# Biases added by VectorE, counts spread by a product and y computed with nodes on the partitions, in a two-layer graph network kernel

## The diff under test

- x1 = sums @ w0 + bias + x: the product of a row of ones with the bias row is left out; VectorE adds the bias, spread over the partitions, to x beforehand (`net0`).
- The sums of edge_attr lie as attributes x nodes, with the counts in row 96. Before, they were transposed, divided by the counts per partition, and the means transposed back and copied. Now one product with a matrix whose last row is ones (`cnt_row`) puts the count of each node into all 96 partitions, and VectorE multiplies the sums as they lie by 1/count (`aT`).
- y: before, features x nodes, then bias b4 on ScalarE, then a transpose. Now z3 is the stationary operand, the product gives nodes x features at once, and VectorE adds b4 to x1 beforehand. The last stage of `net` is gone.
- ScalarE waits for `s_agg` before it overwrites the copied sums, which VectorE now reads.

```diff
@@ -169,8 +169,8 @@
         group_f = sb("group_f", [P, G])
         group0_f = sb("group0_f", [P, G])
         rank_col = sb("rank_col", [P, NT])
-        ones1 = sb("ones1", [1, P])
-        bias_row = sb("bias_row", [1, D])
+        cnt_row = sb("cnt_row", [FC, FE])
+        bias_bc = sb("bias_bc", [P, D])
         table = sb("table", [P, P])
         lists8 = sb("lists8", [P, 8])
         w0 = sb("w0", [D, D])
...
@@ -184,7 +184,7 @@
         b1 = sb("b1", [P, MH])
         b2 = sb("b2", [P, MH])
         b3 = sb("b3", [P, MH])
-        b4 = sb("b4", [P, 1])
+        b4_bc = sb("b4_bc", [P, D])
         ba = sb("ba", [P, 1])
 
         src_st = sb("src_st", [P, NST * J], i32)
...
@@ -294,16 +294,14 @@
         x1_t = sb("x1_t", [TN, D])
         h_t = sb("h_t", [TN, D])
         hT = sb("hT", [D, TN])
-        cnt1 = sb("cnt1", [TN, 1])
-        rcnt = sb("rcnt", [TN, 1])
-        agg_t = sb("agg_t", [TN, FE])
+        cnt1 = sb("cnt1", [FE, TN])
+        rcnt = sb("rcnt", [FE, TN])
         aT = sb("aT", [FE, TN])
         z1 = sb("z1", [P, MH, TN])
         z2 = sb("z2", [P, MH, TN])
         att = sb("att", [P, TN])
         h2 = sb("h2", [P, MH, TN])
         z3 = sb("z3", [P, MH, TN])
-        yT = sb("yT", [P, TN])
         y_t = sb("y_t", [TN, D])
 
 
...
@@ -742,7 +739,7 @@
             pe.wait_ge(s_alp, J)
             pe.wait_ge(s_over, 17)
             nc.tensor.matmul(N0[0:1, 0:P], worst[:, :], ident[:, :], start=True, stop=True).then_inc(s_worst, 1)
-            pe.wait_ge(s_wab, MH + 3)
+            pe.wait_ge(s_wab, MH + 4)
             pe.wait_ge(s_wts, 16 * N_WTS)
 
             def window_b(s, q, par):
...
@@ -791,16 +788,16 @@
                 if stage == 0:
                     pe.wait_ge(s_emit, t + 1)
                     pe.wait_ge(s_y, t + 1)
-                    nc.tensor.matmul(N0[0:TN, 0:D], acc_t[:, :], w0[:, :], start=True, stop=False)
-                    nc.tensor.matmul(N0[0:TN, 0:D], ones1[0:1, 0:TN], bias_row[:, :], start=False, stop=True)
-                    nc.tensor.transpose(N0[0:TN, 384:384 + FC], accb_t[:, :], ident[0:FC, 0:FC]).then_inc(s_accp, 1)
+                    nc.tensor.matmul(N0[0:TN, 0:D], acc_t[:, :], w0[:, :], start=True, stop=True)
+
+                    nc.tensor.matmul(N0[0:FE, 384:384 + TN], cnt_row[:, :], accb_t[:, :], start=True, stop=True
+                                     ).then_inc(s_accp, 1)
                 if stage == 1:
                     pe.wait_ge(s_h1, t + 1)
                     pe.wait_ge(s_agg, 3 * (t + 1))
-                    nc.tensor.transpose(N0[:, 128:128 + TN], h_t[:, :], ident[0:TN, 0:TN])
-                    nc.tensor.transpose(N0[0:FE, 256:256 + TN], agg_t[:, :], ident[0:TN, 0:TN]).then_inc(s_tp, 1)
+                    nc.tensor.transpose(N0[:, 128:128 + TN], h_t[:, :], ident[0:TN, 0:TN]).then_inc(s_tp, 1)
                 if stage == 2:
-                    pe.wait_ge(s_tT, 2 * (t + 1))
+                    pe.wait_ge(s_tT, t + 1)
                     for m in range(MH):
                         col = slice(m * P, (m + 1) * P)
                         nc.tensor.matmul(N1[:, m * P:m * P + TN], w1x[:, col], hT[:, :], start=True, stop=False)
...
@@ -831,14 +828,11 @@
                 if stage == 6:
                     pe.wait_ge(s_z3, MH * (t + 1))
                     for c in range(MH):
-                        last = nc.tensor.matmul(N1[:, 0:TN], w4[:, c, :], z3[:, c, :],
+                        last = nc.tensor.matmul(N1[0:TN, 0:D], z3[:, c, :], w4[:, c, :],
                                                 start=c == 0, stop=c == MH - 1)
-                    last.then_inc(s_yp, 1)
-                if stage == 7:
-                    pe.wait_ge(s_yT, t + 1)
-                    nc.tensor.transpose(N0[0:TN, 0:D], yT[:, :], ident[:, :]).then_inc(s_yt, 1)
-
-            EARLY, LATE = {2: 2, 3: 4, 4: 6}, {0: 0, 1: 1, 2: 3, 3: 5, 4: 7}
+                    last.then_inc(s_yt, 1)
+
+            EARLY, LATE = {2: 2, 3: 4, 4: 6}, {0: 0, 1: 1, 2: 3, 3: 5}
 
             def superblock(s, i, v, with_net):
                 r = i % PER
...
@@ -853,7 +847,7 @@
                         pick(v, r, q)
                         if q:
                             scatter(s, q - 1, 1 - par, r, v)
-                    if with_net:
+                    if with_net and q in LATE:
                         net(s - 3, LATE[q])
                 if PAT[r] == "P":
                     scatter(s, Q - 1, (i + Q - 1) % 2, r, v)
...
@@ -1108,7 +1102,6 @@
                 if part == 2:
                     act.wait_ge(s_tp, t + 1)
                     nc.scalar.activation(hT[:, :], N0[:, 128:128 + TN], ACT.Copy).then_inc(s_tT, 1)
-                    nc.scalar.activation(aT[:, :], N0[0:FE, 256:256 + TN], ACT.Copy).then_inc(s_tT, 1)
                     act.wait_ge(s_z1p, t + 1)
                     for m in range(MH):
                         nc.scalar.activation(z1[:, m, :], N1[:, m * P:m * P + TN], ACT.Relu, bias=b1[:, m:m + 1]
...
@@ -1125,8 +1118,6 @@
                     for m in range(MH):
                         nc.scalar.activation(z3[:, m, :], N0[:, m * P:m * P + TN], ACT.Relu, bias=b3[:, m:m + 1]
                                              ).then_inc(s_z3, 1)
-                    act.wait_ge(s_yp, t + 1)
-                    nc.scalar.activation(yT[:, :], N1[:, 0:TN], ACT.Identity, bias=b4[:, :]).then_inc(s_yT, 1)
 
             def frame(s, i, v, emit, carry=True, flushed=True):
 
...
@@ -1141,6 +1132,8 @@
                 if emit:
                     t = s - 3
                     act.wait_ge(s_accp, t + 1)
+                    if not (isinstance(s, int) and s == 3):
+                        act.wait_ge(s_agg, 3 * t)
                     nc.scalar.activation(acc_t[:, :], sla[1 - r][:, 0:TN], ACT.Copy)
                     nc.scalar.activation(accb_t[:, :], slb[1 - r][0:FC, 0:TN], ACT.Copy).then_inc(s_emit, 1)
                 if carry:
...
@@ -1410,7 +1403,9 @@
             dve.wait_ge(s_wts, 16 * N_WTS)
             for c in range(MH):
                 nc.vector.tensor_copy(wab[:, c, :], wa[:, c:c + 1].to_broadcast([P, P])).then_inc(s_wab, 1)
-            nc.vector.memset(ones1[:, :], 1.0).then_inc(s_wab, 1)
+            nc.vector.memset(cnt_row[:, :], 0.0).then_inc(s_wab, 1)
+            dve.wait_ge(s_wab, MH + 3)
+            nc.vector.memset(cnt_row[FE:FC, :], 1.0).then_inc(s_wab, 1)
 
             sort(2)
             sort(3)
...
@@ -1538,12 +1533,15 @@
                 nc.vector.tensor_tensor(sla[b][:, ds(base, wide)], sla[b][:, ds(base, wide)], SK[:, 0:wide], ALU.add
                                         ).then_inc(s_aflush, 1)
 
+            def net0(t):
+                dve.wait_ge(s_x, t * 16 + 16)
+                nc.vector.tensor_tensor(x_t[:, :], x_t[:, :], bias_bc[0:TN, :], ALU.add).then_inc(s_xb, 1)
+
             def net1(t):
-                dve.wait_ge(s_x, t * 16 + 16)
+                dve.wait_ge(s_xb, 2 * t + 1)
                 dve.wait_ge(s_accp, t + 2)
                 nc.vector.tensor_tensor(x1_t[:, :], N0[0:TN, 0:D], x_t[:, :], ALU.add).then_inc(s_x1, 1)
-                nc.vector.tensor_scalar(cnt1[:, :], N0[0:TN, 384 + FE:384 + FC], 1.0, None, ALU.max
-                                        ).then_inc(s_agg, 1)
+                nc.vector.tensor_scalar(cnt1[:, :], N0[0:FE, 384:384 + TN], 1.0, None, ALU.max).then_inc(s_agg, 1)
                 dve.wait_ge(s_x1, t + 1)
                 nc.vector.bn_stats(bn6[0:TN, :], x1_t[:, :]).then_inc(s_nrm2, 1)
                 dve.wait_ge(s_agg, t * 3 + 1)
...
@@ -1554,8 +1552,7 @@
                 dve.wait_ge(s_nrm2, t * 5 + 2)
                 nc.vector.tensor_scalar(var_eps[:, :], mv[:, 1:2], EPS, None, ALU.add).then_inc(s_nrm2, 1)
                 dve.wait_ge(s_agg, t * 3 + 2)
-                nc.vector.tensor_scalar(agg_t[:, :], N0[0:TN, 384:384 + FE], rcnt[:, 0:1], None, ALU.mult
-                                        ).then_inc(s_agg, 1)
+                nc.vector.tensor_tensor(aT[:, :], accb_t[0:FE, :], rcnt[:, :], ALU.mult).then_inc(s_agg, 1)
                 dve.wait_ge(s_std2, t + 1)
                 nc.vector.reciprocal(rstd[:, :], std[:, :]).then_inc(s_nrm2, 1)
                 dve.wait_ge(s_nrm2, t * 5 + 4)
...
@@ -1567,10 +1564,13 @@
                 nc.vector.tensor_tensor(h2[:, :, :], z2[:, :, :], att[:, :].unsqueeze(1).to_broadcast([P, MH, TN]),
                                         ALU.mult).then_inc(s_h2, 1)
 
+                nc.vector.tensor_tensor(x1_t[:, :], x1_t[:, :], b4_bc[0:TN, :], ALU.add).then_inc(s_xb, 1)
+
             def net_y(t):
                 dve.wait_ge(s_yt, t + 1)
+                dve.wait_ge(s_xb, 2 * t + 2)
                 dve.wait_ge(s_out, t * 16 + 16)
-                nc.vector.tensor_tensor(y_t[:, :], N0[0:TN, 0:D], x1_t[:, :], ALU.add).then_inc(s_y, 1)
+                nc.vector.tensor_tensor(y_t[:, :], N1[0:TN, 0:D], x1_t[:, :], ALU.add).then_inc(s_y, 1)
 
             def superblock(s, i, v, after, with_net, with_y):
```

(12 more changed lines are left out.)

## The computation

```python
def _L0_gnn_ref(input, all_edge_type, src, dst, weight, alpha, bias):
    feats = input @ weight
    alp = tbl[all_edge_type] + tbl[t_et]
    out = jax.ops.segment_sum(feats[src] * alp, dst, num_segments=n)
    return out + bias

def _L1_gnn_ref(x, edge_index, edge_attr, ...):
    agg = scatter_mean(edge_attr, row, x.shape[0])     # sum / max(count, 1)
    h = jnp.concatenate([x, agg], axis=1)
    h = jax.nn.relu(h @ W1 + b1) @ W2 + b2
    h = h * jax.nn.sigmoid(h @ Wa + ba)
    h = jnp.concatenate([x, h], axis=1)
    return jax.nn.relu(h @ W3 + b3) @ W4 + b4

h = jnp.maximum(_layernorm(x), 0.0)
x = x + _L0_gnn_ref(h, edge_type_201, src, dst, weight, alpha, bias)
h = jnp.maximum(_layernorm(x), 0.0)
x = x + _L1_gnn_ref(h, edge_index, edge_attr_96, ...)
return x
```

## Baseline

| | |
|---|---|
| time, median of 3 | 5975.32 us (5975.11 to 5977.3) |
| profiled execution, own time | 5977.1 us |
| its span | 5975.3 us, 119514 instructions |
| PE / PEld busy | 4466.5 us (75%) / 4144.7 us (69%) |
| DVE busy | 4292.9 us (72%) |
| ACT busy | 1855.2 us (31%) |
| POOL busy | 4205.4 us (70%) |
| chain that ended last | PE 67%; DVE 10%; issue 4%; ACT 3%; POOL 2% |

### Its profile

The page is one execution under the profiler, slowest core; times in us unless marked ns, Lnnn a source line. Parts: engine busy times, 40 slices in busy tenths (PEclk is TensorE's granted clock), DMA queues, the critical chain, the costliest instruction groups (busy, mean ns, idle before and its releaser), DMA issues.

```text
span 5975.3 us, 119514 instructions
## 1 busy us (share of the span) xinstructions
PE 4466.5 (75%) x33449; PEld 4144.7 (69%) x33449; DVE 4292.9 (72%) x9612; ACT 1855.2 (31%) x4192; POOL 4205.4 (70%) x4047
## 2 busy tenths in 40 slices
PE   0000000028869999999999999999999999999998
PEld 0000000003329999999999999999999999999997
DVE  4999968975537677767677776767777777767774
ACT  3343323211112333333333333333333333333333
POOL 0688888887117777777777777777777777777774
PEclk9999999999979999999999999999999999999998
DMA  4222232245327777776777777676777768677773
GB/s 123 84 69 70 71 116 92 80 117 163 94 65 229 203 201 216 202 220 182 208 213 200 218 203 219 181 221 197 201 219 198 220 192 224 185 202 215 201 227 88
DMA packets 661133, 1020.24 MB, mean 171 GB/s; under 512 B 156178, under 2 KB 462608, under 8 KB 658303
## 3 DMA queue, kind: packets, MB, share of 16 engines
q1 hardware_dynamic: 477458, 753.56, 39.2%
q0 software_dynamic: 124800, 204.64, 16.8%
q10 hardware_dynamic: 58154, 53.66, 3.5%
HBM read 935.90 MB, written 72.96 MB: 169 GB/s over the span
## 4 chain that ended last, share of the span: by engine, by line
PE 67%; DVE 10%; issue 4%; ACT 3%; POOL 2%; ACTq 2%; DMA 1%; DVEq 0%; SPq 0%; POOLq 0%
PE bank L768 27%; PE bank L785 15%; PE bank L754 10%; PE bank L721 3%; PE bank L729 3%; DVE area L1340 3%; PE bank L827 2%; PE bank L814 2%; POOL area L672 2%; DVE area L1517 1%; DVE area L1339 1%; DVE area L1349 1%; DVE area L1347 1%; PE bank L807 1%; PE bank L806 1%
## 5 line engine op out<-in xcount | busy, mean ns | idle before, releaser
L672 POOL DMA_INDIRECT area<-in_edge_attr,idx_b x3125 | 3062.5, 980 | 1040.9 <-issue 894.1
L1517 DVE TENSOR_SCALAR area<-bank,rel_t,alp_t 128x224 f32<-128x224 f32 (+1 forms) x3125 | 1285.8, 477 | 743.4 <-PE bank L785 739.3
L768 PE MATMUL bank<-area 128*128 128x128 f32 x14476 | 1721.2, 278 | 3.6 <-DMA area<-h_d 3.5
L768 PEld LDWEIGHTS bank<-area 128*128 128x128 f32 x14476 | 1675.5, 194 | 6.2 <-DMA area<-h_d 3.9
L657 POOL DMA_INDIRECT area<-h_d,src_st x775 | 1105.5, 1426 | 416.8 <-issue 235.9
L785 PE MATMUL bank<-area 128*128 128x224 f32 (+1 forms) x6250 | 1162.2, 334 | 0.0
L785 PEld LDWEIGHTS bank<-area 128*128 128x128 f32 x6250 | 1039.5, 191 | 5.6
L754 PE MATMUL bank<-area 128*97 128x128 f32 x6250 | 805.2, 277 | 86.6 <-issue 46.3
L1496 DVE TENSOR_SCALAR area<-area,win_p 128x640 f32<-128x640 f32 (+1 forms) x1410 | 675.0, 534 | 212.0 <-PE bank L768 204.8
L754 PEld LDWEIGHTS bank<-area 128*97 128x97 f32 x6250 | 731.5, 168 | 94.7 <-issue 85.4
L696 PE MATMUL bank<-ident,area 125*128 125x125 f32 x25 | 6.1, 434 | 1053.3 <-DVE area L1387 1051.7
(11 more groups left out here) (162 smaller groups left out, 4500.7 us busy)
## 6 DMA issues: line engine op xcount, KB each, us to landing
area<-h_d SPq DMA_DIRECT2D x2162, 192.0 KB
area<-rows_d SPq DMA_DIRECT2D x470, 320.0 KB
area<-in_edge_attr,idx_b POOLq DMA_INDIRECT x3125
gat_d<-area SPq DMA_DIRECT2D x155, 320.0 KB, 2.4
area<-gat_d SPq DMA_DIRECT2D x155, 320.0 KB
area<-h_d SPq DMA_DIRECT2D x188, 256.0 KB
area<-sorted ACTq DMA_DIRECT2D x376, 50.0 KB
area<-h_d,src_st POOLq DMA_INDIRECT x775
```

The lines of the kernel that those rows point to most:

```text
L672: gp.indirect_dma_start(ring[:, j, 0:FE], None, edge_attr_96[:, :], bass.IndirectOffsetOnAxis(ap=idx_b[b][:, j:j + 1], axis=0)).then_inc(s ...
L768: last = nc.tensor.matmul(GB[half][:, kk * P:(kk + 1) * P], ohs[q % 2][:, at:at + P], hwin[q][:, at_win(q, k) + c, :], start=c == 0, stop= ...
L1517: last = nc.vector.tensor_scalar(ohd[par][:, k, 0:wide], IO[:, 0:wide], rel_t[b][:, j:j + 1], alp_t[b][:, j:j + 1], ALU.is_equal, ALU.mult)
```

## Expected

TensorE was taken to set the pace in the loop. Gains of 53 us (picked), 3 (staged) and 5 (last nets) sum to 61, less about 8 for gathers: 5922 us predicted, range 5902 to 5955.

## On the chip

The edit hardly moved the run time (-0.37%).

The changed kernel took 5952.65 us (median of 10 runs, 5944.93 to 5961.42) beside 5975.26 us of the kernel before (10 runs, 5967.86 to 5978.96): a ratio of 0.9963, 95% interval 0.9954 to 0.9971. It is faster by 22.6 us, less than half of the 53 us forecast, though inside the range.

What follows compares the result with a forecast made beforehand.

Steps and rivals of the forecast that it cites:

- superblocks 3 to 124, if no gather is waited for: Looped part: 53 us gain over 94 picked superblocks and 3 us over the 31 staged ones, before the deduction for gathers.
- of that lost to the gathers of edge_attr: GpSimd's gathers run nearly without a pause, waiting 4.3 us a round where the change takes 4.5; about 8 us taken off.
- the tail: Last three nets, nothing overlapping: y's copy and transpose and the bias product go, 1.6 us a net, 5 us gain.
- The rival about the waits at the loop's return: TensorE's ten unnamed waits of about 4.6 us at the window product may be for gathers, losing gains ahead; no chance given.
- The terms on TensorE in a picked superblock: Bias product gone 0.39 us, y's transpose 0.11, means' transpose 0.08, y's wider products 0.02 back: 0.56 us each.
- The transpose of the means: On TensorE in a picked superblock, its removal should give about 0.08 us, being as narrow as y's transpose.
- The counts' product: On TensorE in a picked superblock, it replaces a transpose of 0.22 us and was given the same time.
- The term on the staged superblocks: 31 staged superblocks lose two ScalarE copies, get two VectorE additions of about 0.28 us: 0.1 us gain each, 3 us.
- The strongest way to the slower side: VectorE's additions land on the chain in staged superblocks and slow the gathers too: 5990 us; slower overall was given 0.03.

## Review

### Why the prediction was wrong

The direction was right, but the gain was 22.6 us (5975.26 to 5952.65 us) where 53 were forecast. Between the two profiled executions, 5975.3 and 5952.0 us, it lies like this (superblocks are counted from their product with acc_t):

| part | forecast gain | measured gain |
|---|---|---|
| up to superblock 3 | 0 | -11.2 |
| superblocks 3 to 124, if no gather is waited for | 56 | 54.6 |
| of that lost to the gathers of edge_attr | -8 | -23.5 |
| the tail, behind superblock 124 | 5 | 3.3 |

The 54.6 us are measured with 4 of every 5 gathers in both kernels (3991.6 to 3937.0 us). With all gathers that stretch gave 31.1 us (4013.7 to 3982.6), which leaves 23.5 lost.

**The main cause is the gathers of edge_attr: the forecast took 8 us off its gain for them, and they took about 23.** By the times of whole kernels, the change gave 49.6 us with 4 of 5 gathers (5959.18 to 5909.6 us; by the ratios 44) and 22.6 with all, so 22 to 27 us were lost. A round of eight superblocks takes 262.30 us instead of the 260.96 that it takes with 4 of 5 gathers, most of it in the step through the loop's return (26.43 us instead of 25.67) and in the one behind it; and one step at the end of the loop takes 29.96 us instead of 20.45.

The step of the prediction that failed is how it sized this term. In 3600 us GpSimd waited 58.4 us for TensorE, 4.3 us a round, and it set 4.5 us of gain a round against that. Its own terms come to 3.6 us a round (six picked superblocks of 0.56, two staged ones of 0.1), less than the 4.3, and with 4 of 5 gathers the change did give 3.8 (264.74 to 260.96 us). Yet with all gathers only 2.6 came through (264.88 to 262.30), and GpSimd still waited 27.4 us for TensorE. So the average wait of GpSimd was no measure of what could be had: a staged step takes TensorE 20.6 us and a picked one 36.6, while each superblock's gathers take 32.5, which would explain how TensorE waits for gathers around the staged superblocks while GpSimd waits for TensorE elsewhere.

That the 56 us came out so near is in part luck. With 4 of 5 gathers the staged superblock in the middle of a round lost 0.54 us (19.96 to 20.50), where 0.1 of gain was forecast, and the step through the loop's return gained 0.77 (26.44 to 25.67), as an unexplained wait of TensorE there shrank from 4.6 to 3.9 us.

This is the chain of the changed kernel at a loop's return (start us, us, what); it runs through GpSimd's gathers and their landing to TensorE:

```profile
4141.35 0.94 POOL area L669
4142.29 0.30 issue
4142.60 5.54 DMA area<-in_edge_attr,idx_b
4148.14 0.14 issue
4148.27 1.32 PE bank L751 x10
...
4155.96 4.42 DMA area<-in_edge_attr,idx_b
4160.38 0.14 issue
```

A gather holds GpSimd for 0.94 us and the next starts 1.25 us after it. 25 of them and the start of the next list take 32.5 us a superblock in both kernels, GpSimd's waits for TensorE left out (mean over superblocks 20 to 109). TensorE's round had 264.88 over 8, 33.1 us a superblock, before the change, and has 260.96 over 8, 32.6 us, after it when 4 of 5 gathers run. The gathers had under a fiftieth to spare before, and after the change next to nothing. The runs do not separate GpSimd's pace from the time that a gather takes to land: with fewer gathers both have more room. The Trainium skill says on the page Perfetto Trace Analysis, section DMA Instruction — SWDGE (GPSIMD), that the profile's end of such an instruction is the end of making its descriptors and not the landing of the data. The trace agrees: the rows give 0.94 us to the instruction and 4.42 to 5.54 us from its start to the landing, 0.14 us before the product that used it. Whoever takes the 0.94 us for the gather thinks it done 3.5 us or more too early.

**Where the lost time shows at its plainest** is the step out of the loop. TensorE does not run through the loop's return there, so no wait of another kind hides one for gathers, and a staged superblock, done in 20.6 us while its gathers take 32.5, uses up the lead of the gathers. In the changed kernel TensorE stands twice (timeline of its matmuls: start us, us, engine, line, what, idle before it and its releaser):

```profile
5723.48 2.42 PE L751 MATMUL bank<-area 128*97 128x128 f32 x10 [2.44 <-DMA area<-in_edge_attr,idx_b]
...
5730.52 2.42 PE L751 MATMUL bank<-area 128*97 128x128 f32 x10 [2.83 <-DMA area<-in_edge_attr,idx_b]
5732.73 5.53 PE L765 MATMUL bank<-area 128*128 128x128 f32 x32
```

The kernel before had one wait of 0.98 us in that place:

```profile
5750.27 1.30 PE L754 MATMUL bank<-area 128*97 128x128 f32 x10 [0.98 <-DMA area<-in_edge_attr,idx_b]
5751.41 3.74 PE L768 MATMUL bank<-area 128*128 128x128 f32 x32
```

The waits cost more than their length: the first products after them run slower, 2.42 us for ten where they take 1.30 here, and 5.53 us for 32 where they take 3.74. The clock granted to TensorE was 0.50 of full speed, the level of 1.2 GHz, from 5723.4 to 5726.0 us and from 5730.5 to 5732.7, and 1.00, that of 2.4 GHz, from 5726.4 to 5727.7 and from 5738.4 to 5740.0.

**The rival about the waits at the loop's return was false.** The prediction held it possible that TensorE's ten waits of 4.6 us each at the window product, which the profile puts to nothing, were waits for gathers. With a fifth fewer gathers GpSimd waited 824.7 us for TensorE, and 12 such waits of about 4.5 us were still there. They are something else, once a loop's return; what, no run shows. In the changed kernel 25 waits at this product, 59.8 us, are put to the landing of gathers, but that sum is not what the gathers cost: 14 of the 25, about 3.7 us each, stand at the loop's return, where TensorE stood 3.9 us each time with 4 of 5 gathers and no wait for any. A round of the kernel before took 264.88 us with all gathers and 264.74 with 4 of 5, so what they caught up under that wait cost nothing. Nor is it a fixed one: in the kernels with 4 of 5 gathers it took 4.6 us before the change, 3.9 after it, and 3.0 with the part of the counts undone.

**The terms on TensorE in a picked superblock** came to 0.56 us and measured 0.64 (37.21 to 36.57). The terms were near the rows as well. The transpose of the means was to save 0.08 us and took 0.09 on the chain. The counts' product, taken as dear as the transpose in its place (0.22 us), took 0.17. With the part of the counts undone a picked superblock took the same 36.56 us, and the transpose of the sums took 0.09 us there, no longer 0.22 as behind the bias product. So the part of the counts gained TensorE nothing: its product costs 0.17 us where two transposes of 0.09 do the same, and the whole 0.64 us is due to the bias and y.

**The term on the staged superblocks had the wrong sign.** They were to gain 0.1 us each, and the ones in a round's middle lost 0.60 (19.97 to 20.57 us in the staged step). The prediction counted VectorE's two new additions and forgot that the counts, 100x1 before, became 96x100. Timelines of a staged superblock, first before the change, then after (start us, us, engine, line, what, idle before it and its releaser):

```profile
4053.09 0.15 DVE L1545 TENSOR_SCALAR cnt<-bank 100x1 f32<-100x1 f32 x1
4053.21 0.29 DVE L1548 BATCH_NORM_STATS2 bn<-x_t 100x6 f32<-100x128 f32 x1
4053.42 0.15 DVE L1550 RECIPROCAL rcnt<-cnt 100x1 f32<-100x1 f32 x1
4053.61 0.18 DVE L1553 BATCH_NORM_AGGREGATE mv<-bn 100x2 f32<-100x6 f32 x1
...
4055.52 0.30 PE L800 MATMUL bank<-ident,h_t 100*128 100x100 f32 x1 [0.57 <-ACT h_t L1104]
```

```profile
4044.19 0.25 DVE L1544 TENSOR_SCALAR cnt<-bank 96x100 f32<-96x100 f32 x1
4044.36 0.28 DVE L1546 BATCH_NORM_STATS2 bn<-x_t 100x6 f32<-100x128 f32 x1
4044.56 0.76 DVE L1548 RECIPROCAL rcnt<-cnt 96x100 f32<-96x100 f32 x1
4045.24 0.12 DVE L1551 BATCH_NORM_AGGREGATE mv<-bn 100x2 f32<-100x6 f32 x1
...
4046.83 0.30 PE L798 MATMUL bank<-ident,h_t 100*128 100x100 f32 x1 [1.42 <-ACT h_t L1098]
```

The reciprocal took 0.15 us and takes 0.76, between two steps of the norm that h_t waits for, and TensorE's wait for h_t grew from 0.57 to 1.42 us. About half of that growth is the reciprocal's: h_t's transpose began 3.77 us after the product with acc_t before, 4.19 us in the changed kernel, and 3.72 with the part of the counts undone, where the wait was 1.04 us. The other half is the bias product's time, which TensorE now spends waiting, so that in a staged superblock its removal gains nothing. The page VectorE: DVE Perf Modes of the Trainium skill, section First, the fixed hardware budget, says that VectorE's reciprocal is an iterative division with a repeat count of 8. The trace agrees in that it is the dear one: on the same 96x100 elements the maximum took 0.25 us and the reciprocal 0.76. With the counts as before, and biases and y as changed, the staged step was 20.16 us instead of 20.50 (4 of 5 gathers in both). It was 19.96 before the change, so 0.34 us of the loss are the counts' and 0.20 lie with the biases and y; VectorE's two additions of 0.28 us are the likely cause of these, which no run tried alone. The kernel with the counts undone was 19 us faster (5890.68 beside 5909.6 us; by the ratios 24). From 2000 to 5600 us its waits for h_t were 10.7 us shorter (39.7 to 29.0) and its unexplained waits at the loop's return 12.1 us shorter (51.0 to 38.9), so about half of those 19 us is shown to be the reciprocal's, and the cause of the other half is open. With all gathers the same undoing gave 2 us by the medians (5950.52 beside 5952.65), within the spread of the runs: the part of the counts costs time, and the gathers hide most of it.

To move the reciprocal behind the norm didn't help: TensorE's wait for h_t fell to 0.98 us, a new one of 0.89 us for the next one-hot matrices came, and the kernel took 5973.14 us. In a staged superblock TensorE waits for VectorE in both places: less work on it helped (the counts undone), another order of it did not.

**The tail** was to give 5 us and gave 3.3: after the product of superblock 124 it took 73.4 us (5901.9 to 5975.3) and takes 70.1 (5881.9 to 5952.0). A net without overlap takes 17.36 us where it took 18.75 (5954.73 less 5935.98), 1.39 us less where 1.6 were taken; the wide reciprocal is in this chain as well, and with the part of the counts undone the tail took 69.2 us.

**The start** (the superblocks begin at about 1780 us, not at 1900) had no term, and it is the second largest miss between the profiled executions. There the first product of the superblocks began at 1792.1 us in the changed kernel and at 1779.7 before, 12.4 us later. 8.6 us of it are there at the first operation that needs dst (119.18 and 127.73 us): SyncE's load of the src columns held its queue for 57.22 us instead of 49.40. In the traces of five further kernels with the changed loads that first product began at 1782.6 to 1789.7 us, in one with the loads as before at 1779.1. All six with the changed loads are 3 us or more behind the two without. So a few of the 12.4 us may belong to the two biases that are now loaded into all partitions, and the rest varies from run to run. This was not tried.

The strongest way to the slower side, the additions of VectorE slowing the gathers and the staged superblocks to 5990 us, named half of it: the staged superblocks did get slower, but the gathers' pace didn't change (each still starts 1.25 us after the last, and a superblock's take 32.5 us in both kernels).

### What to carry to other kernels

An engine off the chain still has a pace: set its time per unit of work beside that of the leading engine (here 32.5 and 33.1 us a superblock) before a gain is summed, as no more than the difference can be had. Less may come through, where the leading engine's units differ in length: here 2.6 us a round of a gain of 3.8, though the other engine had 4.3 to spare. Doing less of the engine that isn't leading, in both kernels, measures such a loss directly; here it split a gain of 49.6 us into 22.6 that came through and 27 that didn't (by the ratios 44 into 22 and 22). A wait that the profile puts to a transfer costs its length only if the engine wouldn't have stood there anyway. And where an operation changes from one column to a hundred, cost it anew for the stretch with the least slack, not for the average one.

### What the runs showed of the hardware

- The counts as a product (two passes) and the counts by two transposes cost TensorE the same in a picked superblock, 36.57 and 36.56 us: on the chain the two fp32 transposes took 0.09 us each and the one fp32 product 0.17.
- VectorE's reciprocal of 96x100 fp32 elements took 0.76 us, a maximum from PSUM on the same shape 0.25 us, a product of two such operands 0.26 us.
- At each return of the loop TensorE stands, in the kernel before, for about 4.6 us, and for nothing that the profile shows in 10 of the 14 times from 2000 to 5600 us; it does so with 824.7 us of slack in the gathers as well as without. The changed kernel stood 3.9 us there and the one with the part of the counts undone 3.0 (4 of 5 gathers); the cause is open. After such waits 32 matmuls that take 3.74 us otherwise took 3.74 to 5.58 us. Right behind waits of 2.44, 2.83 and 4.49 us the granted clock was 0.50, 0.50 and 0.53 and ten products took 2.42 to 2.45 us; behind one of 3.02 us it stayed at 1.00 and they took 1.33.
- A gather of 128 rows of edge_attr had landed 4.42 to 5.54 us after its instruction began on GpSimd, while the instruction itself counts as 0.94 us.
